# One message-passing layer of a graph network: window sums of two groups in one strip of 36 nodes, and one load of edge data per four groups

## The chip, the cores and the metric

The kernel runs on one core of a Trainium2 chip. The metric is the time of one execution on the device in microseconds, the median of several runs. TensorE is called PE (PEld for its weight loads), VectorE DVE, ScalarE ACT, GpSimd POOL and SyncE SP in the rows of the profile.

## The reference

There are 6250 nodes of 160 numbers (64 scalars, 32 vectors of 3) and 206250 edges, sorted by the node they end in (dst). `y = l[edge_src]` below is a gather of one node's row per edge; the segment sums add the messages of all edges of a node.

```
h = relu(layernorm(x))                       # per node
l0, l1 = linear(h) * a                       # per node, 64 scalars and 32x3
w = relu(edge_attr_10 @ W_fc1) @ W_fc2       # per edge, 192 weights from 10 radial numbers
y0, y1 = l0[src], l1[src]
e0, e1 = edge_attr_4[:, :1], edge_attr_4[:, 1:4]
m0 = w0 * y0 * e0
m1 = (w1 * y0)[:, :, None] * e1[:, None, :]
m2 = (w2 * e0)[:, :, None] * y1
m3 = w3 * sum_d(y1 * e1)
s  = segment_sum(m, dst, 6250)
out = x + self_linear(h) * a + linear(s) * a
```

## The kernel before

**Node stage.** 49 blocks of 128 nodes are normalised and multiplied, and the rows l (160 numbers) are stored to a table in DRAM. In the profile this ends at about 74 us.

**Edge stage.** Edges are taken in tiles of 128, one edge per partition, four tiles to a group (512 edges): 403 groups, a turn being four groups and a pair two turns. Each engine runs a program of its own, written out by hand and looped over pairs; semaphores that count finished instructions tie them together. For a group g:

- SP loads the radial rows (`rad`), the source index (`idx`) and the four numbers of each edge (`attr_sb`) for two groups at a time, one of two halves each (`load_half`, L234 to L248).
- GpSimd gathers four tiles of table rows into `y`, one indirect DMA per tile (`gather_group`, L381). `y` holds four groups, so a gather waits until VectorE has done with the group four back.
- TensorE multiplies the radial rows by W_fc1 (`fc1`, L887, 512 columns), ScalarE applies relu (L487), TensorE multiplies by W_fc2 (`fc2`, L894, 192 columns per tile).
- VectorE (`messages`) builds `hot`, which says for each edge which of the W = 32 nodes of the strip it ends in (L680), and four copies of it times the edge's numbers (`weigh`, L686). It forms the products `dots` (L656) and `dot` (L661), and the messages `msg` (L667, L672, L677) from the weights in PSUM and the gathered rows.
- TensorE (`windows`) sums over the edges of a tile by multiplying `msg` by `hot`: 4 x 32 = 128 columns (L922) and 2 x 32 = 64 columns (L924) for each tile, collected in one of two PSUM banks `ps_s`. A matmul of float32 appears as two instructions.
- VectorE (`accumulate`, L742) adds the bank in four pieces to `acc` in SBUF, at the column of the group's first node, which it reads from `base_i` into a register.

In its order TensorE runs fc1(g), fc2(g-1), windows(g-2). VectorE runs messages(g), accumulate(g-1). `hot` and `msg` have two slots. Beside it, once per pair, a block of 128 finished nodes is taken from `acc`, multiplied (`last_linear`, L906 to L912), added to x (`finish`, L727) and stored.

If a group's edges don't fit in its strip, or the sorting is too uneven, all engines take another path (`general`), which this input doesn't take.

Of the kernel before, what the change touches and what calls it, by code (L numbers as in the profile page):

```python
# [6 lines left out]
P = 128  # L7
N = 6250
# [19 lines left out]
W = 32  # L28
# [4 lines left out]
GROUPS = TURNS * G  # L33
TILES = GROUPS * T
# [8 lines left out]
FIN = 6 * W  # L43
EP = TILES * P
# [20 lines left out]
def gnn_layer(nc, x, src, dst, radial, attr, avec, w_lin, w_lin_z, w_self, w_self_z, w_last, wf1, wf2, out):  # L65
    ctx = ExitStack()
    with ctx:
# [15 lines left out]
        base_f = sb("base_f", [1, GROUPS])  # L83
        base_i = sb("base_i", [1, GROUPS], I32)
# [10 lines left out]
        w_fc1 = sb("w_fc1", [N_BASIS, N_RADIAL])  # L95
# [77 lines left out]
        ld_idx = [sem(f"ld_idx{c}") for c in range(2)]  # L173
        ld_attr = [sem(f"ld_attr{c}") for c in range(2)]
# [47 lines left out]
        def _(sp):  # L222
# [11 lines left out]
            def load_half(i, c, first):  # L234
                k = i * 2 + c
                if not first:
                    sp.wait_ge(fc1_done, (k - 1) * HALF)
                    sp.sem_inc(sp_passed, 1)
                sp.dma_start(rad[:, c, :], radial[:, bass.ds(k * HALF * GE, HALF * GE)]).then_inc(ld_rad[c], 16)
                if not first:  # L240
                    for j in range(HALF * c, HALF * c + HALF):
                        sp.wait_ge(gathered[j], i * (16 * T))
                    sp.sem_inc(sp_passed, 1)
                sp.dma_start(idx[:, c, :], src[:, bass.ds(k * HALF * T, HALF * T)]).then_inc(ld_idx[c], 16)
                if not first:
                    sp.wait_ge(msg_done, (k - 1) * HALF * 4)
                    sp.sem_inc(sp_passed, 1)
                sp.dma_start(attr_sb[:, c, :, :], attr[:, bass.ds(k * HALF * T, HALF * T), :]).then_inc(ld_attr[c], 16)  # L248

            for c in range(2):  # L250
                load_half(0, c, True)
# [40 lines left out]
            def windowed():  # L292
                for c in range(2):
                    load_half(1, c, False)

                def pair(k):
                    for i in (k * 2, k * 2 + 1):
                        for c in range(2):
                            load_half(i, c, False)
# [772 lines left out]
```

## Time and profile before

| | |
|---|---|
| median of 3 runs | 2117.37 us (2116.59 to 2120.8) |
| profiled execution | 2127.42 us, its span 2125.7 us |
| TensorE busy | 2016.3 us (95%) |
| TensorE weight loads | 1597.6 us (75%) |
| VectorE busy | 1678.9 us (79%) |
| GpSimd busy | 1573.7 us (74%) |
| ScalarE busy | 343.1 us (16%) |
| DMA | 158.30 MB, 74 GB/s |

The span is the time from the first to the last instruction in the trace. Busy is the time in which an engine has an instruction running. TensorE's ends are modelled, so its share says less about how near its limit it is than its pauses do. "issue" as the cause of idle time means that the profile shows nothing that was waited for. The mean of the granted clock of TensorE over the span was 0.933 of full speed.

### The profile page before, as it was taken

How to read it: one execution, taken by the hardware profiler on the slowest of the kernel's cores; microseconds unless marked ns; L12 is line 12 of the kernel's file. 1: busy time of each engine (PE TensorE's matmuls, PEld its weight loads, DVE VectorE, ACT ScalarE, POOL GpSimd, SP SyncE). 2: the span in 40 equal slices, each digit the busy share in tenths (PEclk: the TensorE clock that was granted, in tenths of full speed). 3: DMA queues.
4: the chain of work that ended last, by engine and by line, in shares of the span. 5: the costliest groups of instructions: out<-in, count | busy, mean ns of one | idle time of the engine just before them, and what ended most of it. 6: DMA issues, size and time to landing. Idle time of an engine off the chain costs nothing.

```text
span 2125.7 us, 41982 instructions
## 1 busy us (share of the span) xinstructions
PE 2016.3 (95%) x11466; PEld 1597.6 (75%) x11466; DVE 1678.9 (79%) x4639; ACT 343.1 (16%) x636; POOL 1573.7 (74%) x1637
## 2 busy tenths in 40 slices
PE   6999999999999999999999999999999999999998
PEld 6777777777777777777777777777777877777777
DVE  5488888888788878888888878878787878787786
ACT  5211111111111111111111111111111111111111
POOL 6477777777777777777777777777777777777774
PEclk8699999999999999999999999999898999899897
DMA  4233333333333333333333333333333333333332
GB/s 144 78 72 71 73 72 74 74 73 72 73 75 72 72 75 74 72 74 74 72 74 74 73 74 72 73 75 72 72 75 73 71 75 73 72 72 75 71 73 51
DMA packets 160622, 158.30 MB, mean 74 GB/s; under 512 B 87570, under 2 KB 132534, under 8 KB 160602
## 3 DMA queue, kind: packets, MB, share of 16 engines
q0 software_dynamic: 77376, 132.16, 25.9%
q1 hardware_dynamic: 82088, 24.49, 5.2%
q10 hardware_dynamic: 1138, 1.43, 0.2%
q8 instruction: 8, 0.13, 0.0%
q14 instruction: 12, 0.10, 0.0%
HBM read 149.90 MB, written 8.03 MB: 74 GB/s over the span
## 4 chain that ended last, share of the span: by engine, by line
POOL 37%; issue 26%; DMA 16%; DVE 13%; PE 7%; POOLq 1%; ACT 0%; DVEq 0%; ACTq 0%; SPq 0%
POOL y L381 37%; DMA y<-table,idx 15%; DVE hot L686 4%; DVE msg L667 4%; DVE dot L661 3%; PE ps_s L922 1%; PE ps_w L894 1%; PE ps_s L924 1%; PE ps_h L887 1%; PE ps_w L855 1%; DVE dots L656 1%; PE ps_h L844 0%; POOLq L390 0%; PE ps_w L856 0%; PE ps_h L845 0%
## 5 line engine op out<-in xcount | busy, mean ns | idle before, releaser
L381 POOL DMA_INDIRECT y<-table,idx x1612 | 1539.7, 955 | 524.1 <-issue 483.6
L894 PEld LDWEIGHTS ps_w<-w_fc,hr 100*128 100x128 f32 x3224 | 540.4, 198 | 331.8 <-issue 331.8
L894 PE MATMUL ps_w<-w_fc,hr 100*128 100x192 f32 x3224 | 664.4, 351 | 0.0
L922 PE MATMUL ps_s<-hot,msg 128*128 128x128 f32 x3216 | 482.6, 297 | 66.2 <-DVE msg L677 65.5
L922 PEld LDWEIGHTS ps_s<-hot,msg 128*128 128x128 f32 x3216 | 434.3, 206 | 111.3 <-DVE msg L677 108.6
L487 ACT ACTIVATE hr<-ps_h 100x512 f32<-100x512 f32 x403 | 240.7, 597 | 1674.1 <-PE ps_h L887 1674.1
L887 PE MATMUL ps_h<-rad,w_fc 10*100 10x512 f32 x806 | 463.5, 656 | 1.4 <-issue 1.4
L656 DVE TENSOR_TENSOR dots<-y,attr_sb 128x384 f32<-128x384 f32 x404 | 224.8, 556 | 281.1 <-DMA y<-table,idx 281.0
L924 PE MATMUL ps_s<-hot,msg 128*128 128x64 f32 x3216 | 428.9, 279 | 0.0
L924 PEld LDWEIGHTS ps_s<-hot,msg 128*128 128x128 f32 x3216 | 420.1, 204 | 0.0
L742 DVE TENSOR_TENSOR acc<-acc,ps_s 64x32 f32 (+1 forms) x1612 | 325.9, 202 | 75.6 <-PE ps_s L924 33.9
L667 DVE TENSOR_TENSOR msg<-ps_w,y 128x512 f32<-128x512 f32 x404 | 278.6, 690 | 17.6 <-PE ps_w L894 5.0
L686 DVE TENSOR_TENSOR hot<-hot,attr_sb 128x512 f32<-128x512 f32 x403 | 275.6, 684 | 0.0
L661 DVE TENSOR_REDUCE dot<-dots 128x128 f32<-128x384 f32 x404 | 236.0, 584 | 0.0
L672 DVE TENSOR_TENSOR msg<-ps_w,y 128x384 f32<-128x384 f32 x404 | 220.5, 546 | 0.0
L680 DVE TENSOR_TENSOR hot<-iota_w,dst_rel 128x128 f32<-128x128 f32 x403 | 117.7, 292 | 14.3 <-issue 1.8
L887 PEld LDWEIGHTS ps_h<-rad,w_fc 10*100 10x100 f32 x806 | 102.9, 165 | 30.8 <-issue 2.8
L677 DVE TENSOR_TENSOR msg<-ps_w,dot 128x128 f32<-128x128 f32 x404 | 112.8, 279 | 0.0
L446 ACT ACTIVATE hid<-xres,shift,rstd 128x160 f32 (+1 forms) x98 | 47.9, 510 | 0.5 <-DVE shift L567 0.5
L844 PE MATMUL ps_h<-ident,hid 128*128 128x128 f32 x49 | 18.7, 388 | 20.7 <-ACT hid L446 20.6
L906 PE MATMUL ps_s<-w_out,fin_in 128*128 128x160 f32 x94 | 24.2, 340 | 14.8 <-DVE msg L677 14.8
L906 PEld LDWEIGHTS ps_s<-w_out,fin_in 128*128 128x128 f32 x94 | 15.9, 198 | 22.7 <-issue 22.7
(83 smaller groups left out, 507.8 us busy)
## 6 DMA issues: line engine op xcount, KB each, us to landing
y<-table,idx POOLq DMA_INDIRECT x1612, 2.6
rad<-in_radial SPq DMA_DIRECT2D x202, 40.0 KB
xres<-in_x SPq DMA_DIRECT2D x7, 560.0 KB, 4.9
out<-xres SPq DMA_DIRECT2D x49, 80.0 KB
table<-y SPq DMA_DIRECT2D x6, 560.0 KB, 3.2
idx<-in_src SPq DMA_DIRECT2D x202, 4.0 KB, 1.7
attr_sb<-in_attr SPq DMA_DIRECT2D x202, 16.0 KB
dst_i<-in_dst ACTq DMA_DIRECT2D x1, 808.0 KB, 7.4
```

Of the source, the lines that this page charges most:

```text
L381: nc.gpsimd.indirect_dma_start(out=y[:, j, t, :], out_offset=None, in_=table, in_offset=bass.IndirectOffsetOnAxis(ap=idx[:, j // HALF, col ...
L487: nc.scalar.activation(hr[:, s, :], ps_h[0:N_RADIAL, s, 0:GE], ACT.Relu, scale=K_RADIAL).then_inc(relu_done, 1)
L656: nc.vector.tensor_tensor(dots[:, lo:hi, :, :], vectors(j, lo, hi), attr_of(j, 1, 4, lo, hi).unsqueeze(3).to_broadcast([P, hi - lo, 3, MUL1]),
L661: nc.vector.tensor_reduce(dot[:, lo:hi, :], dots[:, lo:hi, :, :].rearrange("p t d u -> p t u d"), AX.X, ALU.add).then_inc(dot_done, 1)
L667: nc.vector.tensor_tensor(msg[:, s, lo:hi, 0:2 * MUL0].rearrange("p t (k u) -> p t k u", k=2), ps_w[:, s, lo:hi, 0:2 * MUL0].rearrange("p ...
L672: nc.vector.tensor_tensor(msg[:, s, lo:hi, 2 * MUL0:M - MUL1].rearrange("p t (d u) -> p t d u", d=3), ps_w[:, s, lo:hi, 2 * MUL0:NW - MUL1 ...
L686: nc.vector.tensor_tensor(hot[:, s, :, 1:V, :], hot[:, s, :, 0:1, :].to_broadcast([P, T, 4, W]), attr_of(j, 0, 4).unsqueeze(3).to_broadcas ...
L742: nc.vector.tensor_tensor(to, to, p[rows, cols].rearrange("p (v n) -> p v n", n=W), ALU.add).then_inc(acc_done, 1)
L887: nc.tensor.matmul(ps_h[0:N_RADIAL, j % 2, 0:GE], w_fc1[:, :], rad[:, j // HALF, (j % HALF) * GE:(j % HALF + 1) * GE], start=True, stop=Tr ...
L894: ins = nc.tensor.matmul(ps_w[:, s, t, 0:NW], hr[:, s, t * P:(t + 1) * P], w_fc2[:, :], start=True, stop=True)
L922: nc.tensor.matmul(ps_s[:, s, 0:4 * W], msg[:, s, t, 0:P], hot[:, s, t, 1:V, :], start=(t == 0), stop=(t == T - 1))
L924: ins = nc.tensor.matmul(ps_s[:, s, 4 * W:6 * W], msg[:, s, t, P:M], hot[:, s, t, 0:2, :], start=(t == 0), stop=(t == T - 1))
```

## The change

The sums of two groups (a span, SPAN = 2) go to one PSUM bank and share one strip of W = 36 nodes. `accumulate` runs once per span, behind the messages of the group after it, so every second call is gone, and the registers with the strips' first nodes are loaded once per pair. Since `hot` and `msg` were protected by the wait in `accumulate`, VectorE now waits for `win_done` ahead of `which` where no accumulate stands. In `windows` the two matmuls of a tile stand next to each other. The block's `last_linear` and `finish` move with the banks.

The index and the four numbers of an edge come in one array of five int32 (`edges`), loaded for four groups (a turn) at once, two turns ahead. The radial rows of a turn's four groups come in one load of 106 partitions: four bands of 10 rows, 32 partitions apart; `w_fc1` is loaded four times, once for each band. GpSimd waits for VectorE once per two groups, for the later one of the two slots it is going to fill.

```diff
-W = 32
+W = 36
+SPAN = 2
+SPANS = GROUPS // SPAN
+ROW = 32
-        idx = sb("idx", [P, 2, HALF * T], I32)
-        attr_sb = sb("attr_sb", [P, 2, HALF * T, 4])
-        rad = sb("rad", [N_BASIS, 2, HALF * GE])
+        edge = sb("edge", [P, 2, G * T, 5], I32)
+        rad = sb("rad", [(G - 1) * ROW + N_BASIS, 2, GE])
...
+            def load_turn(i, c, first):
                 if not first:
+                    sp.wait_ge(fc1_done, (i - 1) * G)
                     sp.sem_inc(sp_passed, 1)
+                sp.dma_start(rad[:, c, :], radial_rows[:, bass.ds(i * GE, GE)]).then_inc(ld_rad[c], 16)
                 if not first:
+                    sp.wait_ge(msg_done, (i - 1) * G * 4)
                     sp.sem_inc(sp_passed, 1)
+                sp.dma_start(edge[:, c, :, :], edges[:, bass.ds(i * G * T, G * T), :]).then_inc(ld_edge[c], 16)
...
+                if j == 0:
+                    pool.wait_ge(ld_edge[c], turn * 16 + 16)
+                if not first and j % HALF == 0:
+                    pool.wait_ge(msg_done, (i * G + j - G + HALF) * 4)
...
+            def messages(k, j, first):
+                g, s = k * (2 * G) + j, j % 2
+                i = k * 2 + j // G
+                if j % G == 0:
+                    dve.wait_ge(ld_edge[j // G], k * 16 + 16)
+                if j % SPAN == 0 and not first:
+                    dve.wait_ge(win_done, g - 1)
+                which(g, s)
...
+                        messages(k, j, first and j < 2)
+                        if j % SPAN == 0 and (j or not first):
+                            span, s = k * G + j // SPAN - 1, (j // SPAN - 1) % 2
+                            accumulate(span, s, bases[j // SPAN - 1 + begin], first and j == SPAN,
                                        k - LAG if last_of_block and j == 6 else None)
...
-                nc.tensor.matmul(ps_h[0:N_RADIAL, j % 2, 0:GE], w_fc1[:, :], rad[:, j // HALF, (j % HALF) * GE:(j % HALF + 1) * GE],
-                                 start=True, stop=True).then_inc(fc1_done, 1)
+                c, at = j // G, slice(j % G * ROW, j % G * ROW + N_BASIS)
+                nc.tensor.matmul(ps_h[0:N_RADIAL, j % 2, 0:GE], w_fc1[at, :], rad[at, c, :], start=True, stop=True).then_inc(fc1_done, 1)
...
+            def windows(k, j, first, block=None):
+                g, s, bank = k * (2 * G) + j, j % 2, j // SPAN % 2
+                begins, ends = j % SPAN == 0, j % SPAN == SPAN - 1
                 pe.wait_ge(msg_done, g * 4 + 4)
+                if begins and not first:
+                    pe.wait_ge(acc_done, (k * G + j // SPAN - 1) * 4)
                 if block is not None:
+                    last_linear(block, 0, ps_s[:, bank, FIN:FIN + C])
                 for t in range(T):
+                    nc.tensor.matmul(ps_s[:, bank, 0:4 * W], msg[:, s, t, 0:P], hot[:, s, t, 1:V, :],
+                                     start=(begins and t == 0), stop=(ends and t == T - 1), skip_group_check=True)
+                    ins = nc.tensor.matmul(ps_s[:, bank, 4 * W:6 * W], msg[:, s, t, P:M], hot[:, s, t, 0:2, :],
+                                           start=False, stop=(ends and t == T - 1), skip_group_check=True)
                 ins.then_inc(win_done, 1)
...
+                            windows(k, j - 2, first and j < 6, k - LAG if finish and j == 6 else None)
```

VectorE in the pair loop, before: from the end of one group's messages to the next group's (`gathered1` and so on is the arrival of a group's rows, `win_done` the end of its windows).

```order
L677 TENSOR_TENSOR msg<-ps_w,dot 128x4x32 [waits dot_done]
L745 TENSOR_LOAD base_i
L745 ISA x2
L742 ISA [waits acc_done,win_done]
L742 TENSOR_TENSOR acc<-acc,ps_s 64x32
L742 ISA
L742 TENSOR_TENSOR acc<-acc,ps_s 64x3x32
L742 ISA
L742 TENSOR_TENSOR acc<-acc,ps_s 96x32
L742 ISA
L742 TENSOR_TENSOR acc<-acc,ps_s 32x32
```

The same engine after the change, between the two groups of a span and the next span.

```order
L672 TENSOR_TENSOR hot<-iota_w,dst_rel 128x4x36
L648 TENSOR_TENSOR dots<-y,edge 128x384 [waits gathered1]
L690 REGISTER_ALU
L677 TENSOR_TENSOR hot<-hot,edge 128x4x144 [waits hot_done]
L653 TENSOR_REDUCE dot<-dots 128x128 [waits dots_done]
L659 TENSOR_TENSOR msg<-ps_w,y 128x4x128 [waits fc2_done]
L664 TENSOR_TENSOR msg<-ps_w,y 128x4x96
L669 TENSOR_TENSOR msg<-ps_w,dot 128x4x32 [waits dot_done]
L672 ISA [waits win_done]
L672 TENSOR_TENSOR hot<-iota_w,dst_rel 128x4x36
L648 TENSOR_TENSOR dots<-y,edge 128x384 [waits gathered2]
```

Behind the messages of the span's second group no addition is left; the wait for the windows moved to the next `hot`. The order within a group is kept.

GpSimd in its loop, before: one wait for each four gathers.

```order
L377 ISA [waits ld_idx0]
L381 DMA y<-table,idx 128x160 [waits msg_done]
L381 DMA y<-table,idx 128x160 x3
L377 ISA
L381 DMA y<-table,idx 128x160 [waits msg_done]
L381 DMA y<-table,idx 128x160 x3
```

GpSimd after: one wait for each eight.

```order
L367 ISA [waits ld_edge0]
L370 DMA y<-table,edge 128x160 [waits msg_done]
L370 DMA y<-table,edge 128x160 x7
L367 REGISTER_ALU
L370 DMA y<-table,edge 128x160 [waits msg_done]
L370 DMA y<-table,edge 128x160 x7
```

The gathers themselves are the same in number and size.

## Rows read from the trace of the kernel before

**Rows 1.** The waits of the whole span: engine, line, whom it waited for, total, times, longest.

```profile
POOL y L381 <- issue: 483.6, 1479, 33.2
...
DVE dots L656 <- DMA y<-table,idx: 281.0, 351, 8.7
...
PE ps_s L922 <- DVE msg L677: 65.5, 144, 1.4
...
POOL y L381 <- DVE msg L667: 38.1, 125, 0.3
```

**Rows 2.** Order of time: start, length, engine, line, work; first and last gathers and groups.

```profile
74.01 1.17 POOL L381 DMA_INDIRECT y<-table,idx  x1 [33.18 <-issue]
...
77.99 0.95 POOL L381 DMA_INDIRECT y<-table,idx  x1 [0.30 <-issue]
...
80.58 0.56 DVE L656 TENSOR_TENSOR dots<-y,attr_sb 128x384 f32<-128x384 f32 x1 [8.65 <-DMA y<-table,idx]
...
2093.69 0.95 POOL L381 DMA_INDIRECT y<-table,idx  x1 [0.30 <-DVE msg L667]
...
2096.28 0.56 DVE L656 TENSOR_TENSOR dots<-y,attr_sb 128x384 f32<-128x384 f32 x1 [0.81 <-DMA y<-table,idx]
...
2103.69 0.95 POOL L381 DMA_INDIRECT y<-table,idx  x1 [0.30 <-issue]
```

**Rows 3.** Section 5 of the page: costliest groups, busy time, mean ns, idle before.

```profile
L381 POOL DMA_INDIRECT y<-table,idx x1612 | 1539.7, 955 | 524.1 <-issue 483.6
...
L656 DVE TENSOR_TENSOR dots<-y,attr_sb 128x384 f32<-128x384 f32 x404 | 224.8, 556 | 281.1 <-DMA y<-table,idx 281.0
...
L742 DVE TENSOR_TENSOR acc<-acc,ps_s 64x32 f32 (+1 forms) x1612 | 325.9, 202 | 75.6 <-PE ps_s L924 33.9
...
L686 DVE TENSOR_TENSOR hot<-hot,attr_sb 128x512 f32<-128x512 f32 x403 | 275.6, 684 | 0.0
```

**Rows 4.** Order of time, a steady group: GpSimd and VectorE.

```profile
999.94 0.94 POOL L381 DMA_INDIRECT y<-table,idx  x1 [0.30 <-DVE msg L667]
...
1002.53 0.56 DVE L656 TENSOR_TENSOR dots<-y,attr_sb 128x384 f32<-128x384 f32 x1 [0.50 <-DMA y<-table,idx]
...
1003.01 0.68 DVE L686 TENSOR_TENSOR hot<-hot,attr_sb 128x512 f32<-128x512 f32 x1
...
1003.70 0.95 POOL L381 DMA_INDIRECT y<-table,idx  x1 [0.30 <-issue]
...
1005.30 0.28 DVE L677 TENSOR_TENSOR msg<-ps_w,dot 128x128 f32<-128x128 f32 x1
```

**Rows 5.** Order of time, a gather that is long.

```profile
586.26 0.68 DVE L686 TENSOR_TENSOR hot<-hot,attr_sb 128x512 f32<-128x512 f32 x1
586.37 1.39 POOL L381 DMA_INDIRECT y<-table,idx  x1 [0.32 <-issue]
```

**Rows 6.** Order of time, the latest group: its fourth gather and its first product.

```profile
1644.39 0.95 POOL L381 DMA_INDIRECT y<-table,idx  x1 [0.30 <-issue]
...
1650.90 0.55 DVE L656 TENSOR_TENSOR dots<-y,attr_sb 128x384 f32<-128x384 f32 x1
```

**Rows 7.** Busy time by stretches: PE, PEld, DVE, ACT, POOL; granted clock, DMA.

```profile
600.00:1100.00 500.00, 479.11 (x2774) 377.00 (x2773) 405.26 (x1106) 77.05 (x140) 378.73 (x399) 0.96 0.31 73
2080.00:2126.00 46.00, 38.41 (x197) 33.16 (x195) 26.61 (x79) 5.12 (x10) 18.85 (x20) 0.71 0.19 46
```

**Rows 8.** Order of time, TensorE's weight loads at full clock.

```profile
1004.33 1.27 PEld L894 LDWEIGHTS ps_w<-w_fc,hr 100*128 100x128 f32 x8 [0.78 <-issue]
1005.63 0.97 PEld L922 LDWEIGHTS ps_s<-hot,msg 128*128 128x128 f32 x8
1006.52 0.97 PEld L924 LDWEIGHTS ps_s<-hot,msg 128*128 128x128 f32 x8
```

**Rows 9.** Section 6 of the page: DMA issues, KB each, us to landing.

```profile
rad<-in_radial SPq DMA_DIRECT2D x202, 40.0 KB
...
table<-y SPq DMA_DIRECT2D x3, 160.0 KB, 1.9
```

More of the change, by code:

```diff
@@ L62, with gnn_layer @@
 AX = mybir.AxisListType
-def gnn_layer(nc, x, src, dst, radial, attr, avec, w_lin, w_lin_z, w_self, w_self_z, w_last, wf1, wf2, out):
+def gnn_layer(nc, x, edges, dst, radial, radial_rows, avec, w_lin, w_lin_z, w_self, w_self_z, w_last, wf1, wf2, out):
     ctx = ExitStack()
@@ L172, in gnn_layer @@
         table_end = sem("table_end")
[L173 to L174 removed]
+        ld_edge = [sem(f"ld_edge{c}") for c in range(2)]
         ld_rad = [sem(f"ld_rad{c}") for c in range(2)]
@@ L305, in windowed @@
                     store_block(k - (LAG + 1))
-                for c in range(2):
-                    load_half(TURNS - 1, c, False)
+                load_turn(TURNS - 1, 0, False)
                 for b in range(IN_LOOP - 1, BLOCKS):
@@ L312, in general @@
             def general():
-                for loaded in (ld_rad[0], ld_idx[0], ld_attr[0]):
+                for loaded in (ld_rad[0], ld_edge[0]):
                     sp.wait_ge(loaded, 16)
@@ L727, in finish, with accumulate @@
                 nc.vector.scalar_tensor_tensor(xr, frm, a_sb[:, bass.ds(b, 1)], xr, ALU.mult, ALU.add).then_inc(fin_done, 1)
-            def accumulate(g, s, base, first, block=None):
-                dve.wait_ge(win_done, g + 1)
+            def accumulate(span, s, base, first, block=None, done=None):
+                done = span * SPAN + SPAN if done is None else done
+                dve.wait_ge(win_done, done)
                 if block is not None:
@@ L956, in pair @@
                             turn_block(k - LAG, 0, 1)
-                        if j >= 2 or not first:
-                            windows(g - 2, j % 2, first and j < 4, k - LAG if finish and j == 7 else None)
+                        if j >= 2:
+                            windows(k, j - 2, first and j < 6, k - LAG if finish and j == 6 else None)
+                        elif not first:
+                            windows(k - 1, 2 * G - 2 + j, False)
                 pair(0, True, False)
@@ L975, in windowed @@
                 last_linear(IN_LOOP, 0, last_products(IN_LOOP))
-                windows(last - 1, (last - 1) % 2, False)
+                windows(PAIRS, LEFT - 2, False)
                 last_windows()
@@ L1031 @@
     radial[:, :E] = get["edge_attr_10"].T
+    radial_rows = np.zeros(((G - 1) * ROW + N_BASIS, EP // G), np.float32)
+    for j in range(G):
+        radial_rows[j * ROW:j * ROW + N_BASIS] = radial.reshape(N_BASIS, -1, G, GE)[:, :, j].reshape(N_BASIS, -1)
+    numbers = np.concatenate([get["src"].astype(np.int32)[:, None], get["edge_attr_4"].astype(np.float32).view(np.int32)], axis=1)
     arrays = {
         "x": np.ascontiguousarray(padded_rows(get["x"])[:, ORDER]),
-        "src": by_tile(get["src"], 0),
+        "edges": by_tile(numbers, 0),
         "dst": by_tile(get["dst"], get["dst"][-1]),
         "radial": radial,
-        "attr": by_tile(get["edge_attr_4"], 0),
+        "radial_rows": radial_rows,
         "avec": np.ascontiguousarray(padded_rows(get["node_vec1"]).reshape(BLOCKS, P).T),
```

178 lines of the change are left out of this document (78 added, 100 removed).

## The prediction

> **What bounds the kernel now.** I read the waits first, then GpSimd's instructions in order of time, then one steady stretch of VectorE beside them, and the clock by stretches last. In the waits [rows 1] the reader is to see that GpSimd's gathers (L381) wait for nothing: 483.6 us of their idle time are "issue", 0.3 us between one gather and the next, and where VectorE is named the longest is the same 0.3 us. VectorE's first product (L656) waits 281.0 us for the gathered rows, and TensorE's window sums (L922) wait 65.5 us for VectorE. So both others follow GpSimd.
>
> The order of time says it in numbers [rows 2]: the first of 1612 gathers starts at 74.01, the last at 2103.69, 2029.7 us for 1611 steps. Nearly all steps are 1.25 us; 1611 of them would be 2013.8 us. The other 15.9 us are some 45 gathers that last 1.0 to 1.45 us instead of 0.945. Ahead stand 74.0 us of node stage, behind 22.0 us of tail, together the span of 2125.7 us; the execution took 2127.42 us.
>
> Why a gather is sometimes long is seen in [rows 5]: VectorE starts L686 (hot times the edge's numbers) at 586.26, a gather starts at 586.37 and lasts 1.39 us. I compared all long gathers with what VectorE did at their start, and one rule fits them: if L680, L656 or L686 is running, the gather goes on only when it ends. L686 holds a gather up to about 0.55 us after its own start (586.26 + 0.55 = 586.81, less 586.37: 0.44 us, which added to 0.945 makes 1.39), L656 to 0.43. These three multiply or compare two tiles of SBUF. Beside L661 (one input) and L667, L672, L742 (an input in PSUM) no gather is long. The Trainium skill, "SBUF — State Buffer", section "Who interferes with whom", says the same of two SBUF inputs against GpSimd's reads, but infers that building descriptors is not held by such products; by that inference a longer L686 could cost nothing, and the trace's 1.39 us decides against it.
>
> In the steady state the two miss each other by a little [rows 4]. The fourth gather of a group starts at 999.94, L656 at 1002.53 (2.59 later), L686 at 1003.01, and the third gather of the next group at 1003.70, that is 0.14 after the hold ends at 1003.56. Over the groups from [rows 2] (77.99 to 80.58: 2.59) to the last (2093.69 to 2096.28: 2.59) the distance is 2.51 to 2.75 us in 353 of 402, with a mean of 2.62; a gather is met from 2.73 on. The long gathers come where VectorE is late, after TensorE fell to its lower clock, and swings back.
>
> **The change, part by part.**
>
> *Sums of two groups, added once.* L742 has 1612 additions of 202 ns [rows 3]; half go, 806 x 0.202 = 163 us of VectorE, or 0.81 us behind every first group of two. VectorE is not the bound, and this is paid in its waits for gathered rows (281.0 us, which grow). It is worth nothing by itself. A wait for the windows stands where the additions were (which(g) of an even group waits for windows(g-2), the very event that L742 waited for), so VectorE is held by TensorE at the same points; but at every second of them it starts 0.81 us sooner and forgives that much lateness. The block's last products also move one group ahead in TensorE's order, off the point with the tighter wait. [Rows 6] show such a late one: gather at 1644.39, L656 at 1650.90, 6.51 instead of 2.62, so 3.9 us late, and it made four long gathers. I take a third less long gathers: -3 us; bounds -15.9 (none left) and 0.
>
> *A strip of 36 nodes.* L686 grows from 512 to 576 elements. Between L656 and L686 (384 and 512 elements, 556 and 684 ns, [rows 3]) an element costs 1.0 ns, so it lasts and holds 0.064 us more, and a gather is met from 2.67 instead of 2.73. About 50 of the 353 steady distances lie above, by 0.02 us on average: +1 us. In late groups each hold is 0.06 longer: the 30 long gathers left x 0.06 = +2 us. L680 grows by 16 elements; it stands where no steady gather starts. Upper bound for both, if every group met one: 403 x 0.064 = +26 us; lower bound 0, since nothing here gets shorter.
>
> TensorE's window matmuls grow from 128 and 64 to 144 and 72 columns. At the full clock [rows 8] eight of 192 columns (L894) take 1005.63 - 1004.33 = 1.30 us, eight of 128 take 1006.52 - 1005.63 = 0.89: 0.41 for 64 columns, so 0.10 us for 16. Loads of weights for 128 and for 64 columns last the same 0.97 us, so the 64-column matmuls are held by their weights and 72 columns cost nothing. Interleaving the two keeps number and kind of the loads. I take +0.10 us per group, 403 x 0.10 = 41 us of TensorE; bounds 0 and 0.15 (both widths at the column rate). What hides it is TensorE's slack: in 600 to 1100 it is busy 479.1 of 500 us at a clock of 0.96 [rows 7], and 99 groups x 0.10 = 10 us make it 489. It stays under GpSimd's pace, with 11 us in 500 instead of 21. If that cover is gone the price is a rival below. In the tail the clock is 0.71 [rows 7], and there two groups of windows stand on the path: 2 x 0.10 at half clock, with the longer L686, +0.5 us (bounds 0 and 1).
>
> *Loads.* SP issues 202 loads instead of 606. None is waited for now: GpSimd names the index in no long wait, so their end gains nothing. The index shares a tile with the edge numbers and comes once per four groups; both stand in SBUF long before they are read, as two turns are loaded ahead. The radial rows change in size: 106 partitions of 2 KB, 212 KB instead of 40 [rows 9], most of them zeros between the four bands, 101 times. Their issue moves from behind attr_sb's, when VectorE has ended a group, to TensorE's end of the turn's fc1, about 1.3 us ahead of a fourth gather. A store of 160 KB lands 1.9 us after issue [rows 9], so the 212 KB are moving for 2 to 2.5 us and end about when that gather's own rows begin. Each 0.1 us by which a landing is late from 2.67 on is 0.1 us of GpSimd, since L686 then meets a gather. Lower bound 0; upper bound the whole hold once a turn, 101 x 0.6 = +61 us. I take +1, near zero, because today's loads, which are issued 1 us ahead of landings, leave all steady distances within 0.24 us.
>
> *Waits of the gathers.* GpSimd waits for VectorE once per two groups, and one group later than it had to. In [rows 4] VectorE ends a group's L677 at 1005.58, 5.64 us after that group's last gather. The first gather for an even group p starts 11.25 us after the last gather of group p-3, which must now be done: 5.6 us of slack where there were 10.6. Behind that wait all later gathers would queue. The latest group [rows 6] is 3.9 us late, so it costs 0; bounds 0 and 4 us, for the four such places by 1 us each. Fewer waits save nothing either, since the gap is 0.30 us between gathers without any.
>
> *Start.* The copy of bases is 202 instead of 404 numbers, beside TensorE; four weight loads instead of one lie under GpSimd's idle time before 74.01. 0, bounds -0.5 and +1.
>
> **Sum** against the profiled span: 2125.7 - 3 (fewer long gathers) + 1 + 2 (longer holds) + 0.5 (tail) + 1 (loads) = 2127.2, or +1.5. The median of the runs before is 2117.37, 10 us under the profiled 2127.42, so they may hold fewer long gathers and less can be gained; I add the same 1.5 to it. I forecast **2119 us**, no change.
>
> **Rivals.**
>
> *A. Loads and the longer L686 meet a gather every turn.* For it: the margin is 0.14 us and shrinks to 0.08, and five times as many bytes come in one piece. Against it: the time of issue seems to miss the landing. At 0.15 us for each of 101 turns it is +15 us: 2134. It decides from a mean distance above 2.67. Slower.
>
> *B. TensorE becomes the bound.* In 500 us 4% of clock are 20 us lost; with the work at 489 there are 11 left. If the share of the half clock doubled, 500 + 9 = 509 us of TensorE would be needed per 500, about 1.8% of 2030: +36 us, 2153. It decides when the clock falls under 0.94. For it: fewer pauses to catch up in. Against it: the clock falls where TensorE has waited, and it would wait less.
>
> *C. Calmer.* The half clock starts after TensorE's waits for L677; they shrink by 0.10 us per group, and VectorE forgives 0.81 us at every second point. If most falls and long gathers vanish, up to 10 of 15.9 us go: about 2110, faster. Against it: the unprofiled runs seem to hold fewer of them. The Trainium skill, "TensorE: Matmul & The Clock Gate", section "HAM oscillation — how this bites in real kernels", says pauses between groups of matmuls bring the clock down; by that rule fewer pauses mean C.
>
> *D. The change doesn't do what it says:* a stretch of 1024 edges over more than 36 nodes sends all through the general path, several times as long. Its degree of 33 makes 31 nodes on average; I give it next to nothing.
>
> **Chances.** No change 0.43, A 0.22, B 0.08, C 0.26, D 0.01. Runs of before spread over 4 us, so 0.2% (4.2 us) is about what can be told from no change. Forecast and edges of A and C give same 0.42; C and the forecast's lower edge give faster 0.27; A, B, D and the upper edge slower 0.31. The range runs from C's 2109 to past A at 2140, and leaves out B, D and some of A; the likeliest case alone is 2115 to 2123.
>
> **What would show it.** Right: gathers still at 1.25 us steps with no wait longer than 0.3; L686's successor at 750 ns; half the additions; TensorE's share up by 2 points; the sum of gather durations within 5 us of 1539.7. A shows as many gathers of 1.0 to 1.2 us, one a turn, and L656 over 2.67 us behind its gather. B shows as VectorE's L656 no longer waiting for rows and GpSimd waiting for L669. C shows as a clock above 0.95 and a gather sum near 1528. The forecast is wrong if the steps between gathers without a long one are not 1.25.

## The result, and the profile after

The changed kernel takes **2169.73 us** (median of 9 runs, 2163.76 to 2177.59). The kernel before took 2120.56 over 10 runs (2115.78 to 2127.09), the three of its first measurement among them. The ratio is 1.0236 with a 95% interval of 1.0214 to 1.0258: slower by 2.4%, where 2119 us and no change was forecast, and outside the range of 2109 to 2140. The profiled execution took 2172.0 us with a span of 2170.1, 44.4 us more than the span before.

The page of the changed kernel, sections 1 and 2 (busy time by engine; granted clock in 40 slices), 5 (groups) and 6 (DMA issues). L370 is the gather, L648, L677 and L739 are the former L656, L686 and L742.

```profile
PE 2037.0 (94%) x11466; PEld 1640.9 (76%) x11466; DVE 1544.8 (71%) x3835; ACT 342.3 (16%) x636; POOL 1615.0 (74%) x1637
...
PEclk9789999999999999999799999989999899999979
...
L370 POOL DMA_INDIRECT y<-table,edge x1612 | 1581.4, 981 | 532.1 <-issue 523.2
...
L648 DVE TENSOR_TENSOR dots<-y,edge 128x384 f32<-128x384 f32 x404 | 223.9, 554 | 346.1 <-DMA y<-table,edge 344.5
...
L677 DVE TENSOR_TENSOR hot<-hot,edge 128x576 f32<-128x576 f32 x403 | 302.5, 751 | 0.0
...
L739 DVE TENSOR_TENSOR acc<-acc,ps_s 64x36 f32 (+3 forms) x808 | 168.9, 209 | 79.1 <-PE ps_s L930 59.5
...
rad<-in_radial_rows SPq DMA_DIRECT2D x101, 212.0 KB
```

Against [rows 3]: the additions fell from 325.9 to 168.9 us as planned, and the hot product grew from 684 to 751 ns as planned. But the mean of the 1612 gathers rose from 955 to 981 ns, 41.7 us in sum, and that is nearly the whole loss. The waits (in all, times, longest) say what became of the rest:

```profile
POOL y L370 <- issue: 523.2, 1607, 32.1
DVE dots L648 <- DMA y<-table,edge: 344.5, 198, 7.9
...
DVE acc L739 <- PE ps_s L930: 59.5, 63, 4.9
...
POOL y L370 <- DVE msg L669: 8.8, 5, 3.8
```

VectorE finds its rows missing in 198 groups instead of 351, and yet waits 63 us longer for them. In the other half of the groups the rows are there first, and it is VectorE that is late. And GpSimd now waits 5 times for VectorE's messages, 8.8 us in all, up to 3.8 us at once.

The order of time gives the balance. The first gather starts at 72.47 and the last at 2152.90:

```profile
72.47 1.17 POOL L370 DMA_INDIRECT y<-table,edge  x1 [32.08 <-issue]
...
2152.90 0.94 POOL L370 DMA_INDIRECT y<-table,edge  x1 [0.30 <-issue]
```

That is 2080.4 us for 1611 steps, where [rows 2] have 2029.7: +50.7, of which 41.7 are longer gathers and most of the rest the new waits (8.8). The stage ahead is 1.5 us shorter and the tail 4.8 shorter (17.2 instead of 22.0), together +44.4. Before, 44 gathers lasted over 1.0 us, with 13.9 us above 0.945 in sum; now 228 do, with 56.2. In 167 of them the hot product (L677) was running when the gather began, in 53 L648.

**Why VectorE is late** is seen in one stretch, order of time (start, length; engine, line; idle before it and what ended it):

```profile
1013.46 0.26 SPq L239 DMA_DIRECT2D rad<-in_radial_rows  x1
...
1013.74 0.61 DVE L648 TENSOR_TENSOR dots<-y,edge 128x384 f32<-128x384 f32 x1 [1.10 <-DMA y<-table,edge]
...
1016.25 0.94 POOL L370 DMA_INDIRECT y<-table,edge  x1 [0.30 <-issue]
...
1020.59 0.56 DVE L648 TENSOR_TENSOR dots<-y,edge 128x384 f32<-128x384 f32 x1 [2.30 <-DMA y<-table,edge]
1021.07 0.75 DVE L677 TENSOR_TENSOR hot<-hot,edge 128x576 f32<-128x576 f32 x1
1021.24 1.40 POOL L370 DMA_INDIRECT y<-table,edge  x1 [0.30 <-issue]
```

The radial load is issued at 1013.46. The group's fourth gather starts at 1016.25, and its rows are there at 1020.59, 4.34 us later instead of the usual 2.6 [rows 4]. VectorE has been idle for 2.30 us, starts L677 at 1021.07, and this now covers the start of a gather at 1021.24, which lasts 1.40. By stretches of 1 us, with the DMA's share and GB/s in the last two columns:

```profile
1013.00:1014.00 1.00, 1.00 (x6) 0.86 (x6) 0.26 (x1) 0.60 (x1) 0.70 (x2) 1.00 0.08 24
1014.00:1015.00 1.00, 1.00 (x10) 1.00 (x8) 1.00 (x3) 0.00 (x0) 0.70 (x1) 1.00 0.44 86
...
1019.00:1020.00 1.00, 1.00 (x11) 1.00 (x10) 0.00 (x0) 0.00 (x0) 0.70 (x2) 1.00 0.42 125
1020.00:1021.00 1.00, 1.00 (x9) 0.93 (x9) 0.41 (x1) 0.00 (x0) 0.93 (x1) 1.00 0.38 97
1021.00:1022.00 1.00, 1.00 (x3) 0.22 (x3) 1.00 (x3) 0.05 (x1) 0.76 (x1) 1.00 0.30 76
1022.00:1023.00 1.00, 1.00 (x7) 1.00 (x8) 0.97 (x3) 0.96 (x2) 0.70 (x2) 1.00 0.03 7
```

The raised traffic lasts from 1014 to about 1021.5, some 7 us; the load's own 106 packets run from 1014.71 to 1020.01. The traffic of the load and the gathers never takes over 0.44 of the DMA engines' time in a stretch shown, so together they are far from full; the load is nevertheless slow, and rows gathered beside it are late. Taken over all 101 loads, and the groups in which VectorE waited for rows: those whose fourth gather starts 0, 1, 2, 3 and 4 us after the load's issue are served 5.62, 5.75, 5.14, 4.36 and 3.27 us after that gather on average, which from 2 us on is about 7.1 to 7.5 us after the issue each time. Most such groups farther from a load stand at 2.6 to 2.7, some at up to 3.0.

### The profile page after: what moved, and what is told of

Same layout as the page of the kernel before. It is cut to its first block, busy times and chain, and to the rows that moved or that the text cites. A ratio compares the mean times of both kernels' runs of the same rounds, so it can differ in the third digit from the quotient of the medians.

```text
span 2170.1 us, 36041 instructions
## 1 busy us (share of the span) xinstructions
PE 2037.0 (94%) x11466; PEld 1640.9 (76%) x11466; DVE 1544.8 (71%) x3835; ACT 342.3 (16%) x636; POOL 1615.0 (74%) x1637
## 4 chain that ended last, share of the span: by engine, by line
POOL 63%; issue 25%; PE 6%; DMA 1%; DVE 1%; POOLq 0%; ACT 0%; DVEq 0%
POOL y L370 63%; PE ps_w L898 2%; PE ps_s L928 2%; PE ps_h L892 1%; PE ps_s L930 1%; DMA y<-table,edge 1%; POOLq L383 0%; DVE hot L677 0%; POOLq L367 0%; DVE dot L653 0%; PE ps_s L914 0%; DVE acc L739 0%; PE ps_s L915 0%; PE ps_h L910 0%; PE ps_s L910 0%
## 5 line engine op out<-in xcount | busy, mean ns | idle before, releaser
L370 POOL DMA_INDIRECT y<-table,edge x1612 | 1581.4, 981 | 532.1 <-issue 523.2
L928 PE MATMUL ps_s<-hot,msg 128*128 128x144 f32 x3216 | 782.3, 327 | 101.0 <-DVE acc L739 66.6
L928 PEld LDWEIGHTS ps_s<-hot,msg 128*128 128x128 f32 x3216 | 539.7, 206 | 125.7 <-DVE acc L739 73.0
L930 PE MATMUL ps_s<-hot,msg 128*128 128x72 f32 x3216 | 574.3, 262 | 0.0
L930 PEld LDWEIGHTS ps_s<-hot,msg 128*128 128x128 f32 x3216 | 544.8, 205 | 0.0
L648 DVE TENSOR_TENSOR dots<-y,edge 128x384 f32<-128x384 f32 x404 | 223.9, 554 | 346.1 <-DMA y<-table,edge 344.5
L677 DVE TENSOR_TENSOR hot<-hot,edge 128x576 f32<-128x576 f32 x403 | 302.5, 751 | 0.0
L739 DVE TENSOR_TENSOR acc<-acc,ps_s 64x36 f32 (+3 forms) x808 | 168.9, 209 | 79.1 <-PE ps_s L930 59.5
L672 DVE TENSOR_TENSOR hot<-iota_w,dst_rel 128x144 f32<-128x144 f32 x403 | 126.4, 314 | 81.4 <-PE ps_s L930 50.3
L848 PE MATMUL ps_h<-ident,hid 128*128 128x128 f32 x49 | 17.2, 364 | 21.2 <-ACT hid L438 21.0
L488 ACT ACTIVATE fin_in<-acc 128x512 f32 (+1 forms) x49 | 30.5, 623 | 9.8 <-DVE acc L739 9.8
L567 DVE TENSOR_TENSOR y<-ps_w,a_sb 128x320 f32<-128x320 f32 (+1 forms) x28 | 12.0, 441 | 23.5 <-PE ps_w L860 23.5
```

Of the source, the lines that this page charges most:

```text
L370: nc.gpsimd.indirect_dma_start(out=y[:, j, t, :], out_offset=None, in_=table, in_offset=bass.IndirectOffsetOnAxis(ap=edge[:, c, j * T + t, ...
L648: nc.vector.tensor_tensor(dots[:, lo:hi, :, :], vectors(j % G, lo, hi), attr_of(j, 1, 4, lo, hi).unsqueeze(3).to_broadcast([P, hi - lo, 3, ...
L677: return nc.vector.tensor_tensor(hot[:, s, lo:hi, 1:V, :], hot[:, s, lo:hi, 0:1, :].to_broadcast([P, hi - lo, 4, W]), attr_of(j, 0, 4, lo, ...
L739: nc.vector.tensor_tensor(to, to, p[rows, cols].rearrange("p (v n) -> p v n", n=W), ALU.add).then_inc(acc_done, 1)
L928: nc.tensor.matmul(ps_s[:, bank, 0:4 * W], msg[:, s, t, 0:P], hot[:, s, t, 1:V, :], start=(begins and t == 0), stop=(ends and t == T - 1), ...
L930: ins = nc.tensor.matmul(ps_s[:, bank, 4 * W:6 * W], msg[:, s, t, P:M], hot[:, s, t, 0:2, :], start=False, stop=(ends and t == T - 1), ski ...
```

## The experiments

All times are medians with the ratio to the kernel before on the same chip; unless said otherwise they are of 4 to 12 runs. "Long" gathers are those over 1.0 us. Counts of gathers, waits and rows are of one profiled execution each.

### The radial load's number of partitions

The changed kernel with 112 instead of 106 rows (the six added ones are zeros and are read by nothing), and with 107:

```diff
-        rad = sb("rad", [(G - 1) * ROW + N_BASIS, 2, GE])
+        rad = sb("rad", [ROWS, 2, GE])          # ROWS = 112 or 107
-    radial_rows = np.zeros(((G - 1) * ROW + N_BASIS, EP // G), np.float32)
+    radial_rows = np.zeros((ROWS, EP // G), np.float32)
```

> The changed kernel with six more rows of zeros in the radial rows: the load has 112 partitions of 2 KB (224 KB) instead of 106 (212 KB). All else is kept. In the changed kernel's trace the rows of a group that is gathered while this load is under way land late: L648 waits until 4.4 to 5.8 us after the fourth gather's start where the radial load was issued 1 to 3 us ahead of it, against 2.6 us without. Theory S (share): the load of 106 rows is moved by few of the 16 DMA engines, so it takes some 7 us (from issue at 1013.46 to the fall of the moved bytes after 1020.5), and the gather's parts on those engines wait in between; 112 rows go to all 16 and take 1 to 1.5 us. Then landings return to 2.6 us, the sum of the gathers' durations falls from 1581 us to 1540 to 1550 us, and the time is 2116 to 2128 us, within 0.3% of the kernel before. Theory B (bytes): it is the amount, five times that of before in one piece; 6% more bytes make no difference or a little worse: 2170 us. Theory T (TensorE and waits): the wider strip and the rarer waits are the cause: 2165 to 2172 us, with late landings gone or not. The Trainium skill, page DMA: Bandwidth & Descriptors, section on why a DMA increments its semaphore by 16, says that a DMA uses the largest number of engines up to 16 that divides its outermost dimension: 2 for 106 rows, 16 for 112. By that rule S comes out.

> The changed kernel with one more row of zeros: 107 partitions, 214 KB, 1% more bytes. Theory S: the number of DMA engines goes by the divisors of the row count, and 107 is prime, so one engine moves the whole load. It takes about twice the 7 us of 106 rows, most of a turn of 20 us, and nearly every gather has its part on that engine delayed: clearly slower than the changed kernel, 2250 to 2600 us. Theory B (bytes) and theory T (TensorE and waits): 2170 us, no change from 1% more bytes. The rule of the Trainium skill, page DMA: Bandwidth & Descriptors, section on the semaphore's increment by 16, gives one engine for a prime number above 16.

112 rows: 2134.49 us, ratio 1.0067 (1.0044 to 1.009), most of the way back, but 6 us above the range of theory S. 107 rows: 2220.1 us (two runs), ratio 1.0476 (1.0441 to 1.051), bad, but less so than its expectation had it. So 12 KB more make the kernel 35 us faster, and 2 KB more make it 50 us slower: it isn't the bytes.

The packets of the load, one of 2 KB for each row, show its shape in the three traces. With 106 rows 1.8 of them are under way at a time on average, and the last ends 6.8 us after the issue (medians over the loads). With 107 rows it is 0.9 of them and 11.8 us, with 112 rows 10.2 and 2.3 us. Each packet takes about 0.1 us in all three (97, 91 and 118 ns). So the rows go one, two or some ten at a time, according to their number.

The late rows follow this. Groups beside a load of 107 rows are served 12.4 to 12.9 us after its issue at the latest, beside one of 106 rows 7.1 to 7.5. A group whose rows are fetched wholly beside the load gets them after 5.0 to 5.9 us instead of 2.6 with either number. With 107 rows the load lasts longer and so meets two or three groups in a turn: in 348 of 403 groups the first product comes over 3 us behind the fourth gather, where 106 rows have 255. Beside a load of 112 rows delayed landings end 3.7 us after the issue at the latest. The gathers' lines in section 5 of the two pages (112 rows first, then 107):

```profile
L371 POOL DMA_INDIRECT y<-table,edge x1612 | 1554.5, 964 | 525.2 <-issue 524.9
```
```profile
L371 POOL DMA_INDIRECT y<-table,edge x1612 | 1592.2, 988 | 567.5 <-issue 528.0
```

Their long gathers number 122 and 252 (228 at 106 rows); at 107 rows another 36 us lie in gaps between gathers that are longer than the usual 0.30, nearly all of it waits for VectorE:

```profile
POOL y L371 <- DVE msg L670: 38.2, 14, 5.9
```

Of the 49 us by which the profiled span with 107 rows is longer than with 106, 38 lie between the first and the last gather and 8 ahead of the first. The order of time of the kernel with 112 rows shows a load issued right before a fourth gather, which is the worst place at 106 rows; the rows come 2.60 us after the gather at 1022.69:

```profile
1021.65 0.34 SPq L240 DMA_DIRECT2D rad<-in_radial_rows  x1
1022.69 0.95 POOL L371 DMA_INDIRECT y<-table,edge  x1 [0.30 <-issue]
...
1025.29 0.56 DVE L649 TENSOR_TENSOR dots<-y,edge 128x384 f32<-128x384 f32 x1 [1.62 <-DMA y<-table,edge]
```

The Trainium skill, "DMA: Bandwidth & Descriptors", section "Why a DMA increments its semaphore by 16 and not by 1", gives a rule of this shape: a transfer is spread over the largest number of engines up to 16 that divides the outermost dimension, here the rows on both sides, which makes 1 for 107 rows, 2 for 106 and 16 for 112. The three traces agree with it: 0.9, 1.8 and 10.2 packets under way at a time. Which engine took a packet the trace does not say.

### The load alone, added to the kernel before

```diff
+                if c == 1:
+                    if not first:
+                        sp.wait_ge(ld_extra, i * 16)
+                        sp.sem_inc(sp_passed, 1)
+                    sp.dma_start(extra[:, :], rows[:, bass.ds(i * GE, GE)]).then_inc(ld_extra, 16)
```

It loads zeros once a turn behind the second load of the edges' numbers, into a tile that nothing reads; all else is as before, but for a wait for the last of these loads at the very end in the run with 106 rows.

> As the run with the added load of 106 rows, but 112 partitions of 2 KB (224 KB), again into a tile that nobody reads. Theory S: spread over all 16 DMA engines it is through in 1 to 1.5 us and shifts landings by 0.1 to 0.3 us at most: 2117 to 2132 us. Theory B (bytes in one piece): as slow as with 106 rows, 2145 to 2180 us. Theory T: 2117 to 2125 us.

> The kernel before with one load more per turn: 106 partitions of 2 KB into a tile that nobody reads, behind the turn's second attr_sb. The same with 112 partitions gave a ratio of 0.9988 to the kernel before. Theory S (106 rows are moved by two DMA engines, which hold up the gathers' parts for 7 us): landings late by 1 to 3 us for one or two groups a turn; the time 2145 to 2180 us, ratio 1.012 to 1.028. Theory B' (something in the changed kernel's own use of the load matters, not the load's shape): 2117 to 2124 us, as with 112.

112 rows: 2118.28 us, ratio 0.9988 (0.9971 to 1.0004). 106 rows: 2183.69 us, ratio 1.0307 (1.0272 to 1.0342). So the load alone is enough for the whole loss, and costs nothing that can be told when it has 112 rows. With 106 rows it even costs more than the whole change did (3.1% against 2.4%) and more than theory S allowed, so the figure is not the load's share in the changed kernel: there the load stands in another place and VectorE's work differs. Why it costs more here was not tested. Its packets run as in the changed kernel (1.8 at a time, the last ending 6.7 us after the issue). With 106 rows the gathers' line has 259 long ones and a mean of 992, against 955 in [rows 3]:

```profile
L390 POOL DMA_INDIRECT y<-table,idx x1612 | 1599.2, 992 | 523.9 <-issue 491.4
```

### Where the load is issued

The changed kernel with the radial load right behind the edge load, so that SP waits for the messages alone and no longer for fc1:

```diff
                 if not first:
-                    sp.wait_ge(fc1_done, (i - 1) * G)
-                    sp.sem_inc(sp_passed, 1)
-                sp.dma_start(rad[:, c, :], radial_rows[:, bass.ds(i * GE, GE)]).then_inc(ld_rad[c], 16)
-                if not first:
                     sp.wait_ge(msg_done, (i - 1) * G * 4)
                     sp.sem_inc(sp_passed, 1)
                 sp.dma_start(edge[:, c, :, :], edges[:, bass.ds(i * G * T, G * T), :]).then_inc(ld_edge[c], 16)
+                sp.dma_start(rad[:, c, :], radial_rows[:, bass.ds(i * GE, GE)]).then_inc(ld_rad[c], 16)
```

> The changed kernel with 112 radial rows, and the radial load issued right behind the turn's edge load, once VectorE has ended the messages of the turn two back; in the changed kernel it goes out as soon as TensorE has ended that turn's fc1, some 1 us ahead of a fourth gather. In the run with 112 rows the landings were still 0.4 to 1.1 us late in about 50 groups, mostly the seventh of a pair. Theory P (place): the load now moves right after a landing, late ones vanish, gathers sum to 1535 to 1548 us, and the time is 2114 to 2124 us, ratio 0.998 to 1.002. Theory W (strip): the rest is the wider strip: 2130 to 2138 us, no change from 112 rows alone.

> As the run before in this set, but with the changed kernel's 106 rows. It separates shape and place. If the load is on two DMA engines for 7 us, it spans the landing of the next group wherever it is issued: theory S says 2145 to 2175 us. If only the moment of issue mattered (theory P alone), 2115 to 2128 us.

With 112 rows: 2120.72 us, ratio 0.9998 (0.9979 to 1.0016). With 106: 2147.52, ratio 1.0136 (1.0102 to 1.0171). At the old place 112 rows had cost 0.67%: groups whose fourth gather starts up to 0.75 us ahead of the issue were served 3.5 us after it on average, those up to 0.75 us behind the issue 3.0 to 3.1. So of the 2.36% about 1.7 points are the 106 rows and 0.7 the place of issue, taken in this order; taken in the other, 1.0 is the place and 1.4 the rows. Behind the edge load, with 112 rows, there are 71 long gathers, and the page's line for the gathers reads almost as before:

```profile
L368 POOL DMA_INDIRECT y<-table,edge x1612 | 1539.1, 955 | 524.7 <-issue 524.4
```

The rest of the change (half the additions, the strip of 36, fewer waits) is thus worth nothing that can be told: both the +1.5 us of the forecast and zero lie within the interval.

### The strip alone

The kernel before with `W = 36` (twice, on two chips) and with `W = 40`; the edit for 36:

```diff
-W = 32
+W = 36
```

> The kernel before with W = 36 instead of 32 and nothing else: every group's strip is 36 nodes wide, TensorE's windows have 144 and 72 columns, L686 writes 576 elements, the additions stay once per group. With 112 rows the changed kernel is still 0.67% slower than the kernel before, and this run asks whether the wider strip is that rest. Theory W (strip): the longer hold of L686 (0.751 instead of 0.684 us) meets more gathers and TensorE has 0.1 us less pause: 2128 to 2136 us, ratio 1.004 to 1.007. Theory P (place): the rest comes from the moment at which the radial load is issued, not from the strip: 2118 to 2125 us, ratio 0.999 to 1.002.

> The kernel before with W = 36 once more, on the chip of the run beside it, as the candidate for the best version. If its gain holds: 2109 to 2116 us, ratio 0.994 to 0.998 with an interval below 1. If it was that chip's: 2116 to 2122 us.

> The kernel before with W = 40: windows of 160 and 80 columns, L686 with 640 elements. Twice the added work of the strip of 36. Theory C (clock): the clock rises further, to 0.97 or more, but little is left to win: 2106 to 2116 us. Theory E (edge): TensorE's added 0.2 us per group leaves it too little room to catch up after a fall of the clock, late groups last longer, and L686, 0.13 us longer than with 32, meets the next gather in a good part of the groups: 2118 to 2145 us.

W = 36: 2112.27 us, ratio 0.9964 (0.9945 to 0.9983), and again 2112.23, 0.9969 (0.9953 to 0.9985). More work on both engines and a faster kernel, below the ranges of both theories. The mean granted clock over the runs is 0.965 and 0.966, against 0.934 and 0.935 for the kernel before. The first run's busy time by stretches, with the clock behind the five engines, against the 0.96 of [rows 7]:

```profile
600.00:1100.00 500.00, 480.49 (x2763) 377.08 (x2762) 416.93 (x1111) 76.31 (x138) 378.54 (x399) 0.98 0.31 73
1100.00:1600.00 500.00, 477.76 (x2778) 372.95 (x2777) 417.59 (x1113) 75.80 (x137) 378.17 (x401) 0.99 0.31 74
```

W = 40 has the same high clock (0.973) and is slower: 2129.88, ratio 1.0056 (1.0037 to 1.0076). Section 5 of its page and one steady group in order of time say why:

```profile
L686 DVE TENSOR_TENSOR hot<-hot,attr_sb 128x640 f32<-128x640 f32 x403 | 330.1, 819 | 0.0
```
```profile
999.68 0.82 DVE L686 TENSOR_TENSOR hot<-hot,attr_sb 128x640 f32<-128x640 f32 x1
1000.32 1.00 POOL L381 DMA_INDIRECT y<-table,idx  x1 [0.31 <-issue]
```

L686 starts at 999.68 and the gather 0.64 us later; at 684 ns the hold had ended by then (0.55), at 819 ns it hasn't. 143 gathers are long, 135 of them by L686, for 19.7 us. So the kernel is in theory E's range by its holds; the clock did rise as theory C had it. This is the edge that the prediction put 0.14 us away at W = 32 and 0.08 at W = 36.

### More work for TensorE alone

The kernel before, W = 32, with one more matmul of 64 columns ahead of the window sums, its result read by nothing; in every second group (first), or in all (second run):

```diff
+                if s == 0:        # "if True" in the second
+                    nc.tensor.matmul(ps_s[:, s, FIN + C:FIN + C + 64], ident[:, :], ident[:, 0:64], start=True, stop=True)
```

> The kernel before (strip of 32), and for every second group one matmul more in TensorE's order, ident times 64 columns of ident, ahead of the group's windows, into columns of the bank that nobody reads: about 0.21 us per two groups, as much as the strip of 36 adds. VectorE's instructions keep their lengths. The strip of 36 alone gave a ratio of 0.9964 and a mean granted clock of 0.965 over its runs, where the runs of before beside it had 0.934. Theory C (clock): TensorE pauses less between groups, its clock falls less often, VectorE is late less often and fewer gathers are held: clock 0.955 to 0.97, time 2108 to 2117 us, ratio 0.994 to 0.998. Theory R (rhythm): the gain of the strip came from VectorE's longer L686 and L680, which move its instructions against the gathers: clock 0.93 to 0.94, 2117 to 2124 us, ratio 0.999 to 1.001.

> The kernel before (strip of 32) with the added matmul of 64 columns in every group instead of every second: about 0.21 us of TensorE per group, as much as W = 40 adds, while VectorE's L686 keeps its 0.684 us. W = 40 gave 2129.9 us at a clock of 0.973, with 135 gathers held by L686. Theory H (hold): it was the longer L686 that cost W = 40 its time, so this run keeps the clock (0.965 or more) without the holds: 2108 to 2117 us, ratio 0.994 to 0.999, under 45 long gathers. Theory E (edge): TensorE has too little room left to catch up: 2120 to 2135 us here too.

Every second group: 2115.13 us, ratio 0.9987 (0.9968 to 1.0006), clock 0.956. Every group: 2111.14, ratio 0.9967 (0.9945 to 0.9988), clock 0.969. The second is as fast as W = 36, with VectorE's work as it was (L686 685 ns). So work put into TensorE's idle time goes with a higher clock and, in every group, with a kernel 0.3% faster. But that is about twice the work that the strip of 36 adds. The like amount, in every second group, gave 0.13% with an interval that includes 1, between the ratios of the two theories. That the strip's 0.35% comes by TensorE alone is therefore likely but not shown; a part by VectorE's shifted times isn't excluded. Nor did the long gathers vanish: the filler in every group has 60 of them, where its expectation said under 45 and before has 44. Where the gain lies is less clear. In the profiled executions of W = 36 (two) and of the filler in all groups, the stretch from first to last gather is 10.3, 4.1 and 1.4 us shorter than in [rows 2], and the tail behind the last gather 14.7, 13.1 and 14.9 us instead of 22.0; the clock there is 0.91 or more, where before has 0.58:

```profile
2094.00:2126.00 32.00, 24.95 (x114) 22.55 (x112) 15.15 (x50) 3.33 (x7) 8.20 (x9) 0.58 0.14 35
```
```profile
2089.00:2112.00 23.00, 16.67 (x118) 14.79 (x117) 16.08 (x51) 3.78 (x8) 8.53 (x9) 0.96 0.20 48
```

These are the stretches from about 10 us ahead of the last gather to the end, first of before, then of the second run of W = 36. As the profiled execution of before is 7 us above the median of its ten runs, it may have a longer tail than most; how a median run's gain divides between gathers and tail stays open.

### What gives the strip's gain back

If the strip alone gains 0.35% and the change with its load mended gains nothing, the rest costs about 7 us. The trace of the changed kernel with 112 rows behind the edge load names candidates in its waits. 30 of its 71 long gathers are held by the comparison (`which`), which now starts late once a pair of turns, behind the reading of the bases. And TensorE waits for the additions ahead of the window sums, as they now share a bank (second line; the kernel before waits so once, for 0.6 us):

```profile
DVE hot L670 <- issue: 24.2, 50, 2.2
...
PE ps_s L926 <- DVE acc L737: 19.2, 68, 0.4
```

The first was tested, by reading the bases behind the pair's first messages:

```diff
-                    bases = bases_of(k * G - begin, G - 1 + begin)
                     for j in range(2 * G):
                         messages(k, j, first and j < 2)
+                        if j == 0:
+                            bases = bases_of(k * G - begin, G - 1 + begin)
```

> The changed kernel with 112 radial rows issued behind the edge load, and one thing more: the registers with the strips' first nodes are loaded behind the pair's first messages, not at the top of the pair. In the run without that, the clock was 0.967 as with the strip of 36 alone, but the time 2120.7 us instead of 2112.3; there VectorE's hot (L670) waited 50 times for nothing that the profile shows, 24.2 us, and 30 gathers were held by it. Theory L (loads at the top): the register loads delay hot into a gather's start; with them moved those holds vanish: 2112 to 2118 us, ratio 0.996 to 0.999. Theory O (other): the loop's own branch delays it, or the rest lies elsewhere: 2118 to 2124 us.

The mechanism went as expected: the wait is gone, and the comparison holds 1 gather instead of 30 (40 long in all). The time did not: 2118.03 us, ratio 0.9999 (0.9978 to 1.002). The profiled gathers are 3.9 us shorter in sum (1535.2 against 1539.1), the tail 4.8 us longer. Where the 0.3% go is not settled; the shared bank was not tested by itself.

## Why the prediction was wrong, and where it was right

**The step that failed is the term for the loads.** It said that 212 KB "are moving for 2 to 2.5 us and end about when that gather's own rows begin", and took +1 us between bounds of 0 and +61. Their last packet ends 6.8 us after the issue, and rows gathered beside them come up to 7.5 us after it. The estimate came from a store of 160 KB that lands in 1.9 us [rows 9] and took time to go with bytes; the shape of the transfer was the term to look at. 160 KB there are 128 partitions; 106 is a number that this kernel had never loaded, and no row of before could price it. The argument for the lower end (today's small loads disturb nothing) was drawn from loads of 10 and of 128 partitions. Instead of +1 the load cost about 35 us by its row count (2169.73 less 2134.49, from separate sets of runs) and 14 us by its place (2134.49 against 2120.72 behind the edge load), inside the bounds of the term; the range of 2109 to 2140 left them out. The place was wrong too: the term had the load "about 1.3 us ahead of a fourth gather", where it would miss the landing. In the trace the next fourth gather starts anything from 0 to 5 us after the issue, in 14 of 101 cases within a quarter of a us of it. It hangs on TensorE's fc1, which doesn't keep its place when groups are late.

**Rival A had the mechanism.** "Loads and the longer L686 meet a gather" is what happened, and its sign was that the first product comes over 2.67 us behind its gather: the mean is 4.0 us, and 303 of 403 groups lie above. But it was priced at 0.15 us for each of 101 turns, the price of a landing late by a tenth. The landings were late by 1 to 3 us, so each turn moved VectorE off its place by whole microseconds: 184 more long gathers, for 42 us above their usual length, instead of 0.15 us once a turn, and it also held TensorE and the additions (59.5 us of waiting for windows instead of 33.9).

**Waits of the gathers:** 0 taken, bounds 0 and 4; measured 8.8 us in 5 places, the longest 3.8. The slack of 5.6 us was read rightly; what ate it was the lateness above. With 112 rows behind the edge load "issue" is the releaser of 1611 of the 1612 gathers; the other names VectorE, for the usual 0.3 us.

**Additions:** 806 x 0.202 = 163 us less expected, 157 measured, and worth nothing that can be told, as said; L648 waits longer for its rows instead.

**The longer hold:** 64 ns expected, 67 measured (751 less 684), and the edge stands where [rows 4] put it, as W = 40 shows. At 36, with the additions as before, the kernel is no slower but 0.3% faster, so the +3 us of this term are not seen.

**TensorE:** +0.10 us per group expected. At the full clock, from the first window load of a group to the next kind of load it now takes 2.08 us, against 1.98, so the size was right (order of time of TensorE's weight loads, before and after):

```profile
1001.32 1.02 PEld L922 LDWEIGHTS ps_s<-hot,msg 128*128 128x128 f32 x8
...
1003.30 0.25 PEld L887 LDWEIGHTS ps_h<-rad,w_fc 10*100 10x100 f32 x2
```
```profile
999.26 0.35 PEld L928 LDWEIGHTS ps_s<-hot,msg 128*128 128x128 f32 x2
...
1001.34 0.25 PEld L892 LDWEIGHTS ps_h<-rad,w_fc 10*100 10x100 f32 x2
```

Hidden it was, and the strip alone had the higher clock (0.965). Rival B (TensorE as the bound) isn't seen. It was to decide at a clock under 0.94, but the span of the kernel before had 0.933 already. The stretch from 600 to 1100 us fell from 0.96 to 0.92, and yet TensorE is busy for 475.4 us of the 500 there, less than before; VectorE waits longer for rows, not shorter; and the filler in every group, with TensorE busy for 97% of the span, is faster.

**Rival C**, the calmer clock, is real but was no property of this change as it stood: its clock is 0.928, no higher than before. With the load mended it is 0.967. Its two signs, a clock above 0.95 and a gather sum near 1528, are both met by the first run of the strip alone (0.974 and 1529.6 us), the gain there being 6 to 9 us of the 10 allowed. The rule that the prediction took from the Trainium skill, "TensorE: Matmul & The Clock Gate", section "HAM oscillation — how this bites in real kernels", agrees in direction with 0.934 against 0.965.

**Fewer long gathers** (-3 us) was not seen apart: 71 instead of 44 with the load mended, 40 with the bases read later. **Tail:** +0.5 expected, -4.8 measured; the tails of all the profiled executions lie between 13.1 and 22.0 us, so this says nothing of the change.

The best versions found are the kernel before with W = 36 or with the filler matmul in every group, both 0.3% faster than before, and 2.7% faster than the changed kernel.

## What to carry to other kernels

Before merging transfers, write down the number of partitions of the merged one, not only its bytes: padding 106 rows to 112 gave back 35 of 49 us for 6% more bytes. Here 107 rows moved one at a time, 106 two and 112 some ten. A transfer that nobody waits for is not free if its traffic lies beside transfers that someone does wait for; issue it where no landing is near. And when two engines pass each other by a tenth of a microsecond, price a disturbance by how far it throws them off, not by the first collision.

## What the runs showed of the hardware that was not expected

- A load of 106 x 2 KB has 1.8 packets under way at a time and delays gathered rows up to some 7.5 us after its issue; one of 107 x 2 KB has 0.9 and delays them up to 12.9 us, one of 112 x 2 KB 10.2 and up to 3.7 us. The DMA engines' mean share is at most 0.44 in the stretches shown for 106 rows.
- Work added to TensorE can shorten the kernel: four more nodes in the strip, about 0.1 us per group, came with a mean granted clock of 0.965 instead of 0.934 and a ratio of 0.9964; a matmul in every group whose result is thrown away came with 0.969 and 0.9967.
- A product of two SBUF tiles on VectorE holds a gather that starts beside it until about 0.13 us before the product's own end, at 684, 751 and 819 ns alike.
